# Domain rows through a DRAM scratch row and a broadcast read, in a one-block language-model tower

## The chip, the cores and the metric

The kernel runs on one core of one Trainium2 chip. The metric is the device time of one execution in microseconds (us), and of several executions their median. A core has the engines TensorE (PE in the profile; its weight loads are PEld), VectorE (DVE), ScalarE (ACT), GpSimd (POOL) and SyncE (SP), which here issues DMAs only.

## The reference

8192 tokens (64 x 128) pass through three stages; the model width is 256.

```
base = emb_table[token_ids]                      # rows of 256
dom  = domain_map[token_ids]                     # -1, or a domain 0..7
out  = base + 0.1 * sum_d (dom == d) * ((base @ W_exp[d].T) @ W_proj[d].T)     # 8 domains, 32 features each
h    = out
h    = h + attention(layernorm(h))               # 16 heads of 16, causal, every 4th position, window 128
h    = h + ffn(layernorm(h))                     # (x @ We + be) * max(softmax(x @ Wg + bg)), 8 gates
```

The eight domains lie side by side: W_exp makes 8 x 32 = 256 expert features for every token, and the mask keeps the 32 that belong to the token's domain.

## The kernel before

**Chunks and stages.** The tokens are cut into 32 chunks of 256 tokens, two tiles of 128. A chunk goes through a software pipeline: every engine runs the same loop of steps (`run_steps`, n from -1 to 37), and in step n it does the stages of several chunks, the chunk of a stage being n minus that stage's lag. Lag -1 gathers the embedding rows of the next chunk; lag 0 turns them, makes the expert features and masks them; lag 1 projects them back, adds the residual (`h1`) and normalises; lags 2 to 6 are attention, feed-forward and the store. The order of the work within a step is written out by hand in a function `step` for each engine, and engines meet by semaphores alone.

**TensorE's products.** Each product is made of three fp32r passes (high x high, low x high, high x low): 12 matmuls of 256 columns for a chunk. `features_out` (line 740) writes features on partitions, `tokens_out` (line 751) tokens on partitions; `turn` (line 729) transposes four 128x128 pieces; scores are line 841, and probabilities times values line 860. TensorE's order in a step is: k product, projection back, turns of context, of the second normalisation and of base, v product, `spread_domains`, q product, expert product, output product, turn of the first normalisation, feed-forward, scores, context.

**The domain of a token.** `gather` on GpSimd (line 289) fetches, for each tile, 128 rows of 257 words: 256 embedding values and in the last word the token's domain as an integer. Tokens lie on partitions there. The expert features lie with features on partitions and the 256 tokens of the chunk along the free dimension, so the mask needs a tile `dom_row` in which every partition holds the 256 domains of the chunk. Before, this takes three steps:

- `cast_domains` on GpSimd (line 296) casts the two domain columns to bf16 (`dom_bf`).
- `spread_domains` on TensorE (line 775) multiplies, for each tile, a column of `dom_bf` broadcast to 128 x 128 with an identity in bf16, into one PSUM bank (bank 4, which the feed-forward product uses too).
- `save_domains` on ScalarE (line 393) copies the bank into `dom_row`.

`mask_experts` on VectorE (line 589) then compares `dom_row` with each feature's domain and multiplies by the expert product in PSUM, once for each half of the features. `dom_row`, `base` and the other chunk tiles exist twice and alternate.

**SyncE's queue.** SP first issues the loads of ids, constants and the weights of lag 0. It waits there for the first gather and then issues the other weights (`wq`, `wk`, `wv`, `wo`, `we`, `wg`) and three bias rows (lines 252 to 257). In each step it issues four DMAs that spread k into `k_slots` (line 265, lag 2) and one that stores the output (line 273, lag 6).

Of the kernel before, what the change touches and what calls it, by code (L numbers as in the profile page):

```python
# [5 lines left out]
BF16 = mybir.dt.bfloat16  # L6
# [8 lines left out]
DIM = 256  # L15
# [47 lines left out]
def is_first(c):  # L63

    return c.k == 0
# [13 lines left out]
def build_lm_tower(nc, ids, rows, w_exp, w_proj, wq, wk, wv, wo, bo, wg, bg, we, be,  # L79
                   columns, consts, out):  # L80
    ctx = ExitStack()
    with ctx:
        def sb(name, shape, dt=FP32):
            return ctx.enter_context(nc.sbuf_tensor(name, shape, dt))
# [8 lines left out]
        row_domain = const_sb[:, C_DOMAIN:C_DOMAIN + 2]  # L93
        ident_bf = sb("ident_bf", [128, 128], BF16)
        ones_bf = sb("ones_bf", [128, 128], BF16)
# [30 lines left out]
        id_sb = sb("id_sb", [128, 2 * N_CHUNK], INT32)  # L126
        dom_bf = pair("dom_bf", [128, 2], BF16)
        def four(name, shape, dt=FP32):
# [4 lines left out]
        base_lo = pair("base_lo", [128, HALVES, CHUNK], FP32R)  # L133
        dom_row = pair("dom_row", [128, CHUNK])
        expert_t = pair("expert_t", [128, HALVES, CHUNK])
# [42 lines left out]
        def halves(bank):  # L178
# [10 lines left out]
        ps_ffn = ps[:, 4:6, 0:DIM + N_EXP]  # L189
        ps_dom, ps_expert = ps[:, 4, 0:CHUNK], halves(5)  # L190
        ps_v = halves(6)
# [12 lines left out]
                                                   for n in ("base_in", "k_spread", "out_stored"))  # L204
        dom_cast = sem("dom_cast")

        base_turned, dom_spread, expert_done, tok_done, xn1_turned = (
            sem(n) for n in ("base_turned", "dom_spread", "expert_done", "tok_done", "xn1_turned"))
        q_done, k_done, v_done, ctx_done, ctx_turned, attn_done, xn2_turned, ffn_done = (
# [6 lines left out]
                for n in ("scores_masked", "max_done", "scores_shifted", "exp_done",  # L216
                          "probs_turned"))

        base_hi_saved, dom_saved, expert_hi_saved, xn1_saved, xn1_hi_saved, k_saved, q_saved, v_saved, ctx_hi_saved, xn2_saved, \
            xn2_hi_saved, gate_exp_done = (  # L220
                sem(n) for n in ("base_hi_saved", "dom_saved", "expert_hi_saved", "xn1_saved", "xn1_hi_saved", "k_saved", "q_saved",
                                 "v_saved", "ctx_hi_saved", "xn2_saved", "xn2_hi_saved", "gate_exp_done"))
# [14 lines left out]

        out_by_chunk = out.rearrange("(c t p) f -> c p t f", t=2, p=128)
        block = ctx.enter_context(nc.Block())


        @block.sync
        def _(sp):
# [15 lines left out]
            def spread_k(c):  # L259
# [4 lines left out]
                for i in range(4):  # L264
                    sp.dma_start(k_slots[c.par][i:128:4, i, :, :], k_t[c.par][i:128:4, :, :])\
                      .then_inc(k_spread[c.par], 16)

            def step(chunk_of):
                if (c := chunk_of(2)) is not None:
                    spread_k(c)  # L270
                if (c := chunk_of(LAST_LAG)) is not None:
                    sp.wait_ge(out_saved, 2 * c.k + 2)
                    sp.dma_start(out_by_chunk[c.k], out_sb[c.par][:, :, :]).then_inc(out_stored[c.par], 16)

            run_steps(step)
# [5 lines left out]
        def _(pool):  # L281
            def gather(c):
                if is_first(c):
                    pool.wait_ge(ids_in, 16)
                wait_past(pool, h1_saved, c.k - 1)
                wait_past(pool, dom_cast, c.k - 1)
                for t in range(2):
                    at = 2 * c.k + t
                    pool.indirect_dma_start(base[c.par][:, t, :].bitcast(INT32), None, rows,  # L289
                                            bass.IndirectOffsetOnAxis(id_sb[:, at:at + 1], 0))\  # L290
                        .then_inc(base_in[c.par], 16)

            def cast_domains(c):
                pool.wait_ge(base_in[c.par], 32 * c.pair + 32)
                wait_past(pool, dom_spread, c.k - 1)
                pool.tensor_copy(dom_bf[c.par][:, :], base[c.par][:, :, DIM].bitcast(INT32)).then_inc(dom_cast, 1)

# [55 lines left out]
            def step(chunk_of):  # L353
                if (c := chunk_of(3)) is not None:
                    shift_scores(c, 0)
                    shift_scores(c, 1)
                if (c := chunk_of(0)) is not None:
                    cast_domains(c)
                if (c := chunk_of(1)) is not None:
                    layernorm_scalars(0, c)  # L360
                if (c := chunk_of(1)) is not None:
                    add_output_bias(c)
                if (c := chunk_of(-1)) is not None:
                    gather(c)
                    if is_first(c):
                        clear_spreads(0)
                        clear_spreads(1)
                if (c := chunk_of(0)) is not None:
                    save_expert_lo(c)
                if (c := chunk_of(4)) is not None:  # L370
                    layernorm_scalars(1, c)
# [5 lines left out]
        def _(act):  # L377
# [10 lines left out]
            round_weights(("w_proj",), (w_proj_sb,), s_wproj, 16)  # L388

            def save_domains(c):  # L390
                act.wait_ge(dom_spread, c.k + 1)
                wait_past(act, expert_masked, c.k - 1)
                act.activation(dom_row[c.par][:, :], ps_dom, ACT.Copy).then_inc(dom_saved, 1)

# [68 lines left out]
            def step(chunk_of):  # L463
# [11 lines left out]
                if (c := chunk_of(0)) is not None:  # L475
                    save_domains(c)
                    if is_first(c):
                        round_weights(("wq", "wk", "wv"), (wq_sb, wk_sb, wv_sb), s_qkvw, 16 * 3)
# [27 lines left out]
        def _(dve):  # L506

            dve.wait_ge(s_consts, 16)
            dve.tensor_copy(ident_bf[:, :], ident)
            dve.memset(ones_bf[:, :], 1.0)  # L510
# [72 lines left out]
            def mask_experts(c):  # L583

                dve.wait_ge(expert_done, c.k + 1)
                dve.wait_ge(dom_saved, c.k + 1)
                wait_past(dve, expert_lo_saved, c.k - 1)
# [137 lines left out]
        def _(pe):  # L725
# [40 lines left out]

            def spread_domains(c):

                if is_first(c):
                    pe.wait_ge(s_setup_v, 1)  # L770
                pe.wait_ge(dom_cast, c.k + 1)
                wait_past(pe, dom_saved, c.k)
                wait_past(pe, out_saved, 2 * c.k - 10)
                for t in range(2):
                    last = pe.matmul(ps_dom[:, t * TILE:(t + 1) * TILE],  # L775
                                     dom_bf[c.par][:, t:t + 1].to_broadcast([128, 128]), ident_bf[:, :],
                                     start=True, stop=True)
                last.then_inc(dom_spread, 1)

            def expert_product(c):  # L780
# [104 lines left out]
            def feed_forward(c):  # L885
# [3 lines left out]
                wait_past(pe, out_saved, 2 * c.k)  # L889
                pe.wait_ge(dom_saved, at_most_all(c.k + 6))  # L890
                pe.wait_ge(expert_masked, at_most_all(c.k + 6))
# [22 lines left out]
            def step(chunk_of):  # L914
# [10 lines left out]
                if (c := chunk_of(2)) is not None:  # L925
                    v_product(c)
                if (c := chunk_of(0)) is not None:
                    spread_domains(c)
                if (c := chunk_of(2)) is not None:
# [72 lines left out]
```

## Time and profile before

| what | value |
|---|---|
| time, median of 3 runs | 526.15 us (525.61 to 530.41) |
| the profiled execution's own time | 527.66 us |
| its span, first to last instruction | 525.9 us |
| mean granted clock of TensorE over the span | 0.973 of full speed |
| period of a step in the middle of the run | 14.24 us |

The profile shows one execution. The 1.8 us between its own time and its span lie outside of the instructions. Start times below are us from the start of the span; busy time of an engine is the time in which an instruction of it runs. A difference of two starts on one engine is the price of what lies between them, which for pipelined matmuls is smaller than the duration shown for one.

### The profile page before, as it was taken

To read this page: it belongs to the slowest core of one execution; us is meant where nothing else is said; L and a number is where in the kernel's file an instruction comes from. 1 tells how busy PE (TensorE), PEld (TensorE's weight loads), DVE (VectorE), ACT (ScalarE), POOL (GpSimd) and SP (SyncE) were. 2 spreads that over 40 slices of the span, in tenths; PEclk is the share of its full clock that TensorE was granted. 3 is DMA by queue.
4 is the path that set the end of the run, shared out by engine and by line. 5 is a ranking of instruction groups with operands and counts; after the bars stand their busy time and mean duration, and the time that the engine had idled before them with its cause. 6 is when DMAs were issued, how large, how long until landed. Compare 5 with 4: busy or idle time off the path is not lost.

```text
span 525.9 us, 19543 instructions
## 1 busy us (share of the span) xinstructions
PE 475.6 (90%) x7370; PEld 454.4 (86%) x7370; DVE 416.2 (79%) x1014; ACT 401.0 (76%) x1066; POOL 304.8 (58%) x492
## 2 busy tenths in 40 slices
PE   0556979999999999999999999999999999999773
PEld 0455879999999999999999999999999999998772
DVE  2725478888888898888888888888899888887873
ACT  2226559888988888888888888888888888888731
POOL 7344547567666666665667766666666666743300
PEclk9978879999999999999999999999999999999988
DMA  5110101111122111111111121111111111111111
GB/s 163 26 42 20 43 22 41 51 46 56 59 63 62 62 63 54 55 59 62 43 56 53 59 63 62 62 62 56 50 62 62 55 45 53 58 42 42 43 41 41
DMA packets 20626, 28.42 MB, mean 54 GB/s; under 512 B 4276, under 2 KB 14390, under 8 KB 20534
## 3 DMA queue, kind: packets, MB, share of 16 engines
q1 hardware_dynamic: 17462, 18.75, 10.2%
q0 software_dynamic: 3072, 8.43, 6.0%
q8 instruction: 60, 0.98, 0.8%
q14 instruction: 32, 0.26, 0.2%
HBM read 10.39 MB, written 8.39 MB: 36 GB/s over the span
## 4 chain that ended last, share of the span: by engine, by line
PE 84%; DVE 6%; POOL 4%; ACT 3%; issue 3%; DMA 0%; DVEq 0%; POOLq 0%; ACTq 0%
PE ps L751 34%; PE ps L740 26%; PE ps L729 10%; PE ps L860 6%; PE ps L841 6%; ACT v_diag L453 1%; POOL base L289 1%; PE ps L775 1%; DVE ln_raw L576 1%; POOL v_diag L301 1%; POOL k_slots L300 1%; ACT xn_hi L407 1%; POOL ln_rstd L313 1%; DVE h L601 1%; ACT q_t L440 1%
## 5 line engine op out<-in xcount | busy, mean ns | idle before, releaser
L453 ACT ACTIVATE v_diag<-ps 32x128 f32<-32x128 f32 x512 | 137.0, 267 | 6.0
L400 ACT ACTIVATE xn<-h,ln_shift,ln_rstd 128x256 f32<-128x256 f32 x128 | 70.1, 595 | 32.3 <-POOL ln_shift L320 19.3
L345 POOL TENSOR_TENSOR shifted<-scores,score_max 128x512 f32<-128x512 f32 x64 | 65.9, 1050 | 15.3 <-DVE score_max L622 15.1
L289 POOL DMA_INDIRECT base<-rows,id_sb x64 | 63.9, 998 | 17.2 <-issue 14.2
L329 POOL TENSOR_TENSOR expert_lo<-expert_t,expert_hi 128x512 fp32r<-128x512 f32 x32 | 41.0, 1282 | 54.5 <-ACT expert_hi L412 54.5
L310 POOL TENSOR_TENSOR ln_var<-ln_stat,eps 128x2 f32<-128x2 f32 x64 | 12.3, 192 | 101.9 <-DVE ln_stat L580 101.9
L589 DVE SCALAR_TENSOR_TENSOR expert_t<-dom_row,const_sb,ps 128x256 f32<-128x256 f32 x64 | 27.9, 477 | 31.0 <-PE ps L740 31.0
L576 DVE BATCH_NORM_STATS2 ln_raw<-h 128x6 f32<-128x256 f32 x128 | 48.2, 418 | 2.2
L568 DVE TENSOR_TENSOR xn_lo<-ps,xn_hi 128x512 fp32r<-128x512 f32 x64 | 43.0, 671 | 8.8 <-ACT xn_hi L407 8.8
L616 DVE TENSOR_TENSOR scores<-ps,const_sb 128x512 f32<-128x512 f32 x64 | 41.2, 685 | 10.9 <-PE ps L841 10.9
L313 POOL TENSOR_TENSOR ln_rstd<-ln_var,minus_half 128x2 f32<-128x2 f32 x64 | 45.3, 708 | 5.0
L740 PE MATMUL ps<-xn_hi,wk_hi 128*128 128x256 f32 x128 | 40.2, 314 | 8.0 <-DVE scores L616 6.7
L338 POOL TENSOR_TENSOR h_bo<-h,bo_sb 128x512 f32<-128x512 f32 x32 | 41.6, 1301 | 4.8 <-ACT bo_sb L417 4.8
L729 PE MATMUL ps<-const_sb,xn 128*128 128x128 f32 x256 | 38.9, 275 | 5.2 <-ACT xn L400 3.1
L751 PE MATMUL ps<-w_proj_hi,expert_hi 128*128 128x256 f32 x128 | 37.6, 293 | 5.6 <-POOL expert_lo L329 5.6
L740 PE MATMUL ps<-base_hi,w_exp_hi 128*128 128x256 f32 x128 | 37.4, 292 | 4.5 <-DVE base_lo L568 4.5
L629 DVE STREAM_TRANSPOSE probs_t<-probs 128x512 f32<-128x512 f32 x64 | 41.4, 684 | 0.0
L407 ACT ACTIVATE ctx_hi<-ps 128x512 fp32r<-128x512 f32 x32 | 19.2, 601 | 28.7 <-PE ps L729 28.6
L751 PE MATMUL ps<-wf_hi,xn_hi 128*128 128x264 f32 x128 | 39.7, 310 | 1.4 <-DVE xn_lo L568 1.4
L407 ACT ACTIVATE xn_hi<-ps 128x512 fp32r<-128x512 f32 x64 | 38.1, 595 | 3.3 <-PE ps L729 2.3
L622 DVE TENSOR_REDUCE score_max<-scores 128x16 f32<-128x512 f32 x64 | 40.6, 675 | 0.0
L860 PEld LDWEIGHTS ps<-v_diag,probs_t 128*32 128x32 f32 x2048 | 32.2, 108 | 8.4 <-issue 8.3
(121 smaller groups left out, 1768.9 us busy)
## 6 DMA issues: line engine op xcount, KB each, us to landing
k_slots<-k_t SPq DMA_DIRECT2D x128, 64.0 KB, 1.9
out<-out_sb SPq DMA_DIRECT2D x32, 256.0 KB, 2.4
base<-rows,id_sb POOLq DMA_INDIRECT x64, 2.8
w_exp_sb<-w_exp SPq DMA_DIRECT2D x1, 256.0 KB, 2.9
w_proj_sb<-w_proj SPq DMA_DIRECT2D x1, 256.0 KB, 3.1
wq_sb<-wq SPq DMA_DIRECT2D x1, 256.0 KB, 2.9
wk_sb<-wk SPq DMA_DIRECT2D x1, 256.0 KB, 3.2
wv_sb<-wv SPq DMA_DIRECT2D x1, 256.0 KB, 4.4
```

The costliest lines, as they stand in the source:

```text
L289: pool.indirect_dma_start(base[c.par][:, t, :].bitcast(INT32), None, rows, bass.IndirectOffsetOnAxis(id_sb[:, at:at + 1], 0))\
L313: pool.tensor_tensor(L["rstd"][p][:, :], L["var"][p][:, :], minus_half[:, :], ALU.pow)\
L345: pool.tensor_tensor(shifted[j][:, :, :], scores[j][:, :, :], score_max[j][:, :].unsqueeze(2).to_broadcast([128, 16, BLOCK]), ALU.subtract ...
L400: last = act.activation(dst[p][:, t, :], src[:, t, :], ACT.Identity, scale=L["rstd"][p][:, t:t + 1], bias=L["shift"][p][:, t:t + 1])
L407: act.activation(hi[c.par][:, :, :], psum, ACT.Copy).then_inc(saved, 1)
L453: last = act.activation(v_diag[c.par][32 * g:32 * g + 32, b, u, :, :, 0:D_HEAD], ps_v[32 * b:32 * b + 32, :, 64 * u:64 * u + 64] .rearrang ...
L568: dve.tensor_tensor(lo[c.par][:, :, :], psum, hi[c.par][:, :, :].bitcast(FP32), ALU.subtract)\
L576: last = dve.bn_stats(L["raw"][p][:, t, :], src[:, t, :])
L729: last = pe.transpose(dst[:, a, t * TILE:(t + 1) * TILE], src[:, t, a * 128:(a + 1) * 128], ident)
L740: last = pe.matmul(dst[:, m, :], w[:, a, m * 128:(m + 1) * 128], src[:, a, :], start=(a == 0 and n == 0), stop=(a == HALVES - 1 and n == 2))
L751: last = pe.matmul(dst[:, t, :], src[:, a, t * TILE:(t + 1) * TILE], w[:, a, :], start=(a == 0 and n == 0), stop=(a == HALVES - 1 and n == 2))
L860: last = pe.matmul(ps_ctx[32 * b:32 * b + 32, t, 4 * i:4 * i + 4, :], probs_t[c.par][b % 2][:, 4 * (2 * t + b // 2) + i, :], v_diag[c.par] ...
```

## The change

The cast, the two products and the PSUM copy are taken out, with `dom_bf`, `ident_bf`, their semaphores and the waits on them. SP issues two DMAs in their place, for each chunk:

- `domains_out`, the last thing of step n for chunk n+1: it waits for both gathers of the chunk and writes the 256 domain words, which lie on 128 partitions, 2 words each, to one row (1 KB) of a DRAM scratch tensor, a row for each chunk.
- `domains_in`, the first thing of step n for chunk n: it waits for that write and for the mask of the chunk before the last, and reads the row back to all 128 partitions of `dom_row` (128 x 1 KB). `dom_row` is now an integer tile.

`mask_experts` waits for the read instead of the copy; `gather` waits for the write of the chunk that had the buffer before instead of its cast.

```diff
-        dom_row = pair("dom_row", [128, CHUNK])
+        dom_row = pair("dom_row", [128, CHUNK], INT32)
...
+        dom_chunk = nc.dram_tensor("dom_bounce", (N_CHUNK, CHUNK), INT32, kind="Internal").ap()
+        dom_rows = dom_chunk.rearrange("c (t p) -> c p t", t=2)
...
+            def domains_out(c):
+                sp.wait_ge(base_in[c.par], 32 * c.pair + 32)
+                sp.dma_start(dom_rows[c.k], base[c.par][:, :, DIM].bitcast(INT32),
+                             allow_slow_non_contiguous=True).then_inc(dom_out[c.par], 16)
+
+            def domains_in(c):
+                sp.wait_ge(dom_out[c.par], 16 * c.pair + 16)
+                wait_past(sp, expert_masked, c.k - 1)
+                sp.dma_start(dom_row[c.par][:, :], dom_chunk[c.k:c.k + 1, :].to_broadcast([128, CHUNK]))\
+                  .then_inc(dom_in[c.par], 16)
+
             def step(chunk_of):
+                if (c := chunk_of(0)) is not None:
+                    domains_in(c)
                 if (c := chunk_of(2)) is not None:
                     spread_k(c)
                 if (c := chunk_of(LAST_LAG)) is not None:
                     sp.wait_ge(out_saved, 2 * c.k + 2)
                     sp.dma_start(out_by_chunk[c.k], out_sb[c.par][:, :, :]).then_inc(out_stored[c.par], 16)
+                if (c := chunk_of(-1)) is not None:
+                    domains_out(c)
...
-                wait_past(pool, dom_cast, c.k - 1)
+                wait_past(pool, dom_out[c.par], 16 * c.pair)
...
-            def cast_domains(c):
-                pool.wait_ge(base_in[c.par], 32 * c.pair + 32)
-                wait_past(pool, dom_spread, c.k - 1)
-                pool.tensor_copy(dom_bf[c.par][:, :], base[c.par][:, :, DIM].bitcast(INT32)).then_inc(dom_cast, 1)
...
-            def save_domains(c):
-                act.wait_ge(dom_spread, c.k + 1)
-                wait_past(act, expert_masked, c.k - 1)
-                act.activation(dom_row[c.par][:, :], ps_dom, ACT.Copy).then_inc(dom_saved, 1)
...
-            dve.tensor_copy(ident_bf[:, :], ident)
...
-                dve.wait_ge(dom_saved, c.k + 1)
+                dve.wait_ge(dom_in[c.par], 16 * c.pair + 16)
...
-            def spread_domains(c):
-
-                if is_first(c):
-                    pe.wait_ge(s_setup_v, 1)
-                pe.wait_ge(dom_cast, c.k + 1)
-                wait_past(pe, dom_saved, c.k)
-                wait_past(pe, out_saved, 2 * c.k - 10)
-                for t in range(2):
-                    last = pe.matmul(ps_dom[:, t * TILE:(t + 1) * TILE],
-                                     dom_bf[c.par][:, t:t + 1].to_broadcast([128, 128]), ident_bf[:, :],
-                                     start=True, stop=True)
-                last.then_inc(dom_spread, 1)
...
-                pe.wait_ge(dom_saved, at_most_all(c.k + 6))
...
-                if (c := chunk_of(0)) is not None:
-                    spread_domains(c)
```

## Rows read from the trace of the kernel before

**Rows 1.** The page, busy time: us, share of the span, instructions.
```profile
PE 475.6 (90%) x7370; PEld 454.4 (86%) x7370; DVE 416.2 (79%) x1014; ACT 401.0 (76%) x1066; POOL 304.8 (58%) x492
```
**Rows 2.** Windows: stretch, length, busy us of each engine, granted clock, DMA.
```profile
64.00:80.00 16.00, 13.17 (x187) 12.78 (x171) 10.13 (x18) 9.75 (x27) 7.40 (x11) 0.79 0.10 33
...
200.00:250.00 50.00, 49.72 (x751) 48.09 (x751) 44.20 (x107) 42.45 (x111) 32.05 (x53) 1.00 0.18 60
```
**Rows 3.** Waits of PE from 60 to 460 us: total, times, longest.
```profile
PE ps L740 <- DVE scores L616: 2.8, 1, 2.8
```
**Rows 4.** Timeline of PE, 257.8 to 262.4: start, duration, engine, line, instruction.
```profile
257.90 0.28 PE L751 MATMUL ps<-w_proj_hi,expert_hi 128*128 128x256 f32 x1
258.02 0.28 PE L751 MATMUL ps<-w_proj_lo,expert_hi 128*128 128x256 f32 x1
...
261.91 0.28 PE L751 MATMUL ps<-wv_hi,xn_lo 128*128 128x256 f32 x1
262.03 0.29 PE L775 MATMUL ps<-ident_bf,dom_bf 128*128 128x128 bf16 x2
262.12 0.36 PE L740 MATMUL ps<-xn_hi,wq_hi 128*128 128x256 f32 x1
262.32 0.28 PE L740 MATMUL ps<-xn_lo,wq_hi 128*128 128x256 f32 x1
```
**Rows 5.** The three removed steps by line: duration min/median/max in ns, first and last start.
```profile
L775 PE MATMUL ps<-ident_bf,dom_bf x64: 219/224/314, 13.5 to 462.4; 128*128 128x128 bf16 x64
...
L393 ACT ACTIVATE dom_row<-ps x32: 378/394/399, 13.9 to 462.8; 128x256 f32<-128x256 f32 x32
...
L296 POOL CAST dom_bf<-base x32: 181/186/644, 13.2 to 459.7; 128x2 bf16<-128x2 int32 x32
```
**Rows 6.** Timelines of POOL, SP, DVE and PE, 251 to 269 us.
```profile
251.85 0.95 POOL L289 DMA_INDIRECT base<-rows,id_sb  x1 [0.30 <-issue]
...
259.24 2.37 SPq L265 DMA_DIRECT2D k_slots<-k_t  x4
...
265.24 0.87 DVE L589 SCALAR_TENSOR_TENSOR expert_t<-dom_row,const_sb,ps 128x256 f32<-128x256 f32 x2 [0.53 <-PE ps L740]
...
268.44 0.83 PE L841 MATMUL ps<-k_slots,q_t 64*32 64x128 f32 x40
```
**Rows 7.** DMA issues: queue, count, KB of one, median us from issue to landing.
```profile
k_slots<-k_t SPq DMA_DIRECT2D x128, 64.0 KB, 1.9
out<-out_sb SPq DMA_DIRECT2D x32, 256.0 KB, 2.4
base<-rows,id_sb POOLq DMA_INDIRECT x64, 2.8
w_exp_sb<-w_exp SPq DMA_DIRECT2D x1, 256.0 KB, 2.9
...
wf_sb<-wg SPq DMA_DIRECT2D x1, 8.0 KB, 4.4
```
**Rows 8.** The chain that ended last, in order of time: start, us, what.
```profile
13.49 0.37 PE ps L775 x2
...
16.57 0.04 DVE expert_t L589
...
26.64 2.88 PE ps L740 x12
...
76.62 0.13 PE ps L775 x2
```
**Rows 9.** Timelines of SP, POOL and PE, 11 to 47 us.
```profile
11.43 0.25 SPq L257 DMA_DIRECT2D bias_row<-bg  x1
...
34.45 2.43 SPq L265 DMA_DIRECT2D k_slots<-k_t  x4
...
35.20 0.95 POOL L289 DMA_INDIRECT base<-rows,id_sb  x1 [0.30 <-issue]
...
46.70 1.16 PE L841 MATMUL ps<-k_slots,q_t 64*32 64x128 f32 x64
```

More of the change, by code:

```diff
@@ L93, in build_lm_tower @@
         row_domain = const_sb[:, C_DOMAIN:C_DOMAIN + 2]
-        ident_bf = sb("ident_bf", [128, 128], BF16)
         ones_bf = sb("ones_bf", [128, 128], BF16)
@@ L126, in build_lm_tower @@
         id_sb = sb("id_sb", [128, 2 * N_CHUNK], INT32)
-        dom_bf = pair("dom_bf", [128, 2], BF16)
         def four(name, shape, dt=FP32):
@@ L189, in build_lm_tower @@
         ps_ffn = ps[:, 4:6, 0:DIM + N_EXP]
-        ps_dom, ps_expert = ps[:, 4, 0:CHUNK], halves(5)
+        ps_expert = halves(5)
         ps_v = halves(6)
@@ L204, in build_lm_tower @@
                                                    for n in ("base_in", "k_spread", "out_stored"))
-        dom_cast = sem("dom_cast")
-        base_turned, dom_spread, expert_done, tok_done, xn1_turned = (
-            sem(n) for n in ("base_turned", "dom_spread", "expert_done", "tok_done", "xn1_turned"))
+        dom_out, dom_in = ([sem(f"{n}{p}") for p in range(2)] for n in ("dom_out", "dom_in"))
+        base_turned, expert_done, tok_done, xn1_turned = (
+            sem(n) for n in ("base_turned", "expert_done", "tok_done", "xn1_turned"))
         q_done, k_done, v_done, ctx_done, ctx_turned, attn_done, xn2_turned, ffn_done = (
@@ L217, in build_lm_tower @@
                           "probs_turned"))
-        base_hi_saved, dom_saved, expert_hi_saved, xn1_saved, xn1_hi_saved, k_saved, q_saved, v_saved, ctx_hi_saved, xn2_saved, \
+        base_hi_saved, expert_hi_saved, xn1_saved, xn1_hi_saved, k_saved, q_saved, v_saved, ctx_hi_saved, xn2_saved, \
             xn2_hi_saved, gate_exp_done = (
-                sem(n) for n in ("base_hi_saved", "dom_saved", "expert_hi_saved", "xn1_saved", "xn1_hi_saved", "k_saved", "q_saved",
+                sem(n) for n in ("base_hi_saved", "expert_hi_saved", "xn1_saved", "xn1_hi_saved", "k_saved", "q_saved",
                                  "v_saved", "ctx_hi_saved", "xn2_saved", "xn2_hi_saved", "gate_exp_done"))
@@ L356, in step @@
                     shift_scores(c, 1)
-                if (c := chunk_of(0)) is not None:
-                    cast_domains(c)
                 if (c := chunk_of(1)) is not None:
@@ L475, in step @@
                 if (c := chunk_of(0)) is not None:
-                    save_domains(c)
                     if is_first(c):
@@ L926, in step @@
                     v_product(c)
-                if (c := chunk_of(0)) is not None:
-                    spread_domains(c)
                 if (c := chunk_of(2)) is not None:
```

## The prediction, made before the changed kernel ran

> **What bounds the kernel now.** I read the page's busy times first: TensorE is busy for 90% of the span, VectorE for 79%, ScalarE for 76% [rows 1]. A share over the whole span mixes stages, so the windows come next. From 64 to 80 us PE works 13.17 of 16 us and its mean granted clock is 0.79; in the middle it works 49.72 of 50 us at clock 1.00 [rows 2]. So there are two regimes: a start in which the first chunks pass from engine to engine, and a dense stretch in which PE never stops. The waits of PE from 60 to 460 us bear this out: the largest is one single wait of 2.8 us [rows 3]. In the dense stretch an edit is worth what it takes out of PE's order of work, and work taken from ScalarE or GpSimd is worth nothing. In the start an edit is worth what it does to the chain of waits, and there the mask of chunk 0 is a link [rows 8].
>
> **What leaves PE in the dense stretch.** Between the last matmul of the v product and the second of the q product lie 262.32 - 261.91 = 0.41 us [rows 4]: 0.12 to the pair of domain products, 0.09 for the pair, and 0.20 from the first to the second q matmul. Where one product of this kind follows another with nothing between, as the projection after the k product, first and second are 0.12 apart [rows 4]. So I put the extra 0.08 down to the switch from the bf16 pair, not to the q product. Without the pair the same stretch is 2 x 0.12 = 0.24, and 0.41 - 0.24 = 0.17 us are saved for each chunk. Bounds: 0.09 if the slow first matmul stays, 0.17 if it goes; I take 0.17, since the slow first matmul is missing exactly where nothing foreign stands ahead. The durations of one, 224 ns [rows 5], are no price: the pair is pipelined.
>
> By the Trainium skill ("TensorE: Matmul & The Clock Gate", section "Wait — 56ns, not 53.3ns?") two back-to-back bf16 matmuls of 128 columns start about 56 ns apart at full clock, which as an estimate makes 0.11 us for the pair and 28 x 0.11 = 3.1 us in all. The rows show the pair at 0.09 and the switch behind it besides, so the sum goes by the rows.
>
> How many chunks gain? The first pair in the dense run that stands on the chain is chunk 4's, at 76.62 [rows 8]; the last pair starts at 462.4 [rows 5]. That is chunks 4 to 31, 28 of them: 28 x 0.17 = 4.8 us; by the lower bound 28 x 0.09 = 2.5. The pairs of chunks 1 to 3 run while PE waits for others, and their removal is worth nothing.
>
> Who is late next? VectorE waits 0.53 us for the expert product before every mask [rows 6], so it has room for 0.17 there; from that product on, PE's own order is unchanged, and with it the distance to the other waits of VectorE. Nothing else becomes the bound.
>
> **The copy and the cast.** 32 copies of 394 ns leave ScalarE and 32 casts of some 186 ns leave GpSimd [rows 5], about 12.6 and 6 us of work. Neither engine bounds the dense stretch, so I cost this at nothing. The cover is PE's full window [rows 2]; without it, ScalarE would give back up to 0.39 us for each chunk.
>
> **What SP gets, in the dense stretch.** The gather of the next chunk is issued at 251.85 and lands 2.8 us later [rows 6, 7], at 254.65. There SP, which has nothing else to do until k is ready at 259.24 [rows 6], issues the write. No row shows a transfer of 256 words of 4 bytes. The nearest are 1.9 (the k spread), 2.4 (the store, into DRAM) and 4.4 us (the 8 KB gate weights, small pieces behind a full queue) [rows 7]. At 2.4 the write lands at 257.1 and the read is issued. The read (128 KB) lies between the k spread of 64 KB, 1.9, and a weight of 256 KB, 2.9 [rows 7]; by bytes 2.2. So `dom_row` is there at 259.3, and the mask of that chunk starts at 265.24 [rows 6]: 5.9 us to spare, 3.2 even with 4.4 and 2.9. Behind the waiting SP stand the four k spreads. They become ready at 259.24, when SP has issued the read (257.1 and one issue of 0.6, a quarter of 2.37 [rows 6]), and so start as before. Their last one is issued 1.8 later and lands at 262.9, and the scores want it at 268.44 [rows 6]: 5.5 us of cover. Both are free here, and the gather's new wait is for a write one period old.
>
> **What SP gets, at the start.** Here the write is not free. SP's first `domains_out` stands behind nine loads, the last issued at 11.43 for 0.25 [rows 9], so it goes out at 11.7. It lands between 13.6 (1.9, an idle queue) and 16.1 (4.4, as the gate weights did on this very queue) [rows 7]. I take 15.5, near the long end, because the gate weights ahead of it land at 14.6 and it comes behind them. The read then takes 1.9 to 2.9, I take 2.2: `dom_row` is there at 17.7 (15.5 to 19.0). Before, the mask of chunk 0 starts at 16.57, fed by the domain products at 13.49, which had kept the expert product waiting [rows 8]; that product can now begin earlier, but the mask will wait for the read. So the mask is 17.7 - 16.57 = 1.1 us later (1.1 earlier to 2.4 later). From the mask to the expert product of chunk 1 at 26.64 [rows 8] VectorE works without a pause (weight splits, bias splits, first residual, statistics), so the whole shift goes on to the end.
>
> One more place: `domains_out` of chunk 2 must wait for a gather issued at 35.20, landing at 38.0, and the read for the write, until 40.4; behind them stands the first k spread, which went out at 34.45 [rows 9]. It now starts at 41.0 and has landed by 41.0 + 1.8 + 1.9 = 44.7, ahead of the first scores at 46.70 [rows 9]. Cost nothing; if the write took over 4.4 there, the excess would show.
>
> **Sum.** -4.8 + 1.1 = -3.7 us. On the profiled execution: 527.66 - 3.7 = 524.0. That execution is 1.5 above the median of the runs, so on the median: 526.15 - 3.7 = 522.4 us. With both unknowns at their ends: -4.8 - 1.1 = -5.9 (520.3) to -2.5 + 2.4 = -0.1 (526.0).
>
> **Rivals.** About 1% (5.3 us, so 520.9 and 531.4) is what a measurement of this kernel can tell from no change.
>
> *More than forecast.* The first write is not held by the loads, and the mask of chunk 0 starts early: 520.3, as above. For it: the pair at 13.49 stops being a link. Against it: the queue ahead is full.
>
> *Slower, at the start.* The first write or read is held so long that the start eats the gain: `dom_row` later than 16.57 + 4.8 = 21.4, that is, write and read together over 9.7 us from 11.7, where the rows make 3.8 to 7.3. Two us beyond that point gives 528.2.
>
> *Slower, in every chunk.* The write of single words is much dearer than any transfer here, and `dom_row` comes after the expert product. The point is a write of 265.24 - 2.2 - 254.65 = 8.4 us. At 10.4 every mask of the dense stretch is 2.0 late: 28 x 2.0 - 4.8 = +51, 577 us. Against it: no landing above 4.4 in the rows. The Trainium skill ("DMA: Bandwidth & Descriptors", section "Rules for kernel authors") speaks for it: a strided last dimension costs one descriptor for each element, here 256. No row of before shows such a write.
>
> *No gain.* The 0.17 is swallowed by a wait that now ends last, or the q product keeps all its time: 526.15 + 1.1 = 527.3. Against it: VectorE's 0.53 [rows 6].
>
> **How the numbers follow.** Forecast 0.50 (own range 520.3 to 526.0), more than forecast 0.20, slower at the start 0.12, slower in every chunk 0.08, no gain 0.10. Faster by over 1%: 0.20 and a twentieth from the forecast's low end, 0.25. Slower by over 1%: 0.08 and the far end of the slow start, 0.11. The rest, 0.64, is within 1%. The range 519.0 to 528.0 leaves out the dear write (0.08), the worse half of the slow start (0.06) and some 0.04 below.
>
> **What would show it.** Right: the period of a step falls from 14.24 to about 14.07 us; the second q matmul starts 0.24 us after the last v matmul; no mask after the first few waits for the DMA; the first mask starts near 17.7 and waits for `dom_row`. Wrong: masks or scores waiting for a DMA in the middle of the run; a first q matmul still 0.20 long; a write of over 8 us; a start that ends earlier than before.

## The result and the profile after

The changed kernel takes 664.74 us (median of 4 runs, 660.67 to 668.25) against 526.42 us, a ratio of 1.261 with a 95% interval of 1.250 to 1.271. It is 138.3 us slower, where the forecast was 522.4 us and the range ended at 528.0. A run's time is the median of all its executions, and its ratio leaves out one that lies over 1.5% above the fastest of the same kernel.

The page of the changed kernel, profiled at 662.37 us with a span of 660.0. The lines are busy time, the packets of all DMAs, the queue that brings the engines their instructions (packets, MB, share of 16 engines), the chain by engine, and one DMA issue with its us to landing.

```profile
PE 510.0 (77%) x7306; PEld 480.5 (73%) x7306; DVE 417.3 (63%) x1013; ACT 393.5 (60%) x1034; POOL 299.5 (45%) x460
...
DMA packets 33936, 32.62 MB, mean 49 GB/s; under 512 B 13493, under 2 KB 27703, under 8 KB 33847
...
q8 instruction: 59, 0.97, 1.3%
...
PE 53%; issue 21%; DVE 10%; DMA 7%; another core or an unknown queue 3%; POOL 3%; ACT 1%; SPq 1%; DVEq 0%; POOLq 0%; ACTq 0%
...
dom_row<-dom_bounce SPq DMA_DIRECT2D x32, 128.0 KB, 5.3
```

TensorE has lost its dense stretch: 77% busy where [rows 1] has 90%. The chain that set the end is now only about half PE's; "issue", where an engine waits for nothing that the profile shows, has 21%, and DMA 7%. Between the two profiled executions TensorE's idle time grows by 99.7 us (660.0 - 510.0 against 525.9 - 475.6) and its busy time by 34.4, with 64 matmuls fewer: its mean granted clock is 0.922 where it was 0.973. The windows say the same (columns as in [rows 2], and 200 to 250 answers to the row there):

```profile
200.00:250.00 50.00, 44.69 (x685) 42.25 (x684) 37.34 (x89) 35.06 (x94) 25.21 (x41) 0.98 0.21 57
...
300.00:350.00 50.00, 38.86 (x629) 36.55 (x630) 33.81 (x82) 29.97 (x80) 22.77 (x35) 0.97 0.23 59
```

The two longest entries of TensorE's waits over the whole run (total, times, longest):

```profile
PE ps L849 <- issue: 29.6, 9, 5.8
PE ps L753 <- DVE expert_t L591: 28.8, 11, 3.8
```

Line 753 waits here, as the projection, for a late mask. Line 849 is the context product, which stops with no releaser shown. From 60 to 460 us the kernel before has 0.6 us in two such stops there, and no wait for a mask.

What SP waited for:

```profile
SPq L277 <- DMA dom_bounce<-base: 245.1, 28, 10.9
SPq L271 <- DMA base<-rows,id_sb: 143.9, 28, 13.7
```

The first line is the write: 245.1 / 28 = 8.8 us each, after an issue of 0.37. From the issue of the write to that of the read it is 9.0 us in the median of the 32 chunks, never under 8.3. The words themselves are gone long before: in the trace's DMA packets the 256 words, and 16 more packets of 4 bytes with them, have all moved 1.1 us after the issue in the median, so nearly 8 us pass between the last packet and the completion that SP waits for. The second line is harmless: SP is early and waits for the gather. One chunk in the timelines of POOL, SP and DVE, which answers to [rows 6]:

```profile
318.83 0.95 POOL L305 DMA_INDIRECT base<-rows,id_sb  x1 [0.30 <-issue]
...
321.65 0.36 SPq L271 DMA_DIRECT2D dom_bounce<-base  x1
330.84 0.33 SPq L277 DMA_DIRECT2D dom_row<-dom_bounce  x1
331.27 4.70 SPq L266 DMA_DIRECT2D k_slots<-k_t  x4
...
335.73 0.87 DVE L591 SCALAR_TENSOR_TENSOR expert_t<-dom_row,const_sb,ps 128x256 f32<-128x256 int32 x2 [4.29 <-issue]
```

The gather lands at 321.6, the write takes 9.2 us, the read about 4.9, and the mask then starts after 4.29 us of idle time on VectorE. The profile calls the releaser "issue"; what ends there is the read. So the path from the landed gather to the mask is 14.1 us long, where the kernel before leaves 10.6. The four k spreads behind the read take 4.70 us to issue in this step, against 2.37 in [rows 6].

Not every mask waits for its read. The idle time of VectorE before the masks, by what ended it (us, times):

```profile
  issue: 55.8, 15
  PE ps L742: 15.5, 13
  DMA dom_row<-dom_bounce: 14.0, 1
```

The first line, 3.7 us each, and the last, the first mask, are waits for the read: these masks start 4.4 to 6.0 us after its issue. Before 13 masks the expert product ended last.

### The profile page after: what moved, and what is told of

Its sections match the earlier page's. It is cut to its first block, busy times and chain, and to the rows that moved or that the text cites. A ratio compares the mean times of both kernels' runs of the same rounds, so it can differ in the third digit from the quotient of the medians.

```text
span 660.0 us, 19320 instructions
## 1 busy us (share of the span) xinstructions
PE 510.0 (77%) x7306; PEld 480.5 (73%) x7306; DVE 417.3 (63%) x1013; ACT 393.5 (60%) x1034; POOL 299.5 (45%) x460
## 2 busy tenths in 40 slices
DMA packets 33936, 32.62 MB, mean 49 GB/s; under 512 B 13493, under 2 KB 27703, under 8 KB 33847
## 3 DMA queue, kind: packets, MB, share of 16 engines
q1 hardware_dynamic: 30774, 22.98, 13.5%
## 4 chain that ended last, share of the span: by engine, by line
PE 53%; issue 21%; DVE 10%; DMA 7%; another core or an unknown queue 3%; POOL 3%; ACT 1%; SPq 1%; DVEq 0%; POOLq 0%; ACTq 0%
PE ps L753 21%; PE ps L742 17%; PE ps L731 6%; PE ps L830 5%; PE ps L849 4%; DMA dom_bounce<-base 3%; DMA dom_row<-dom_bounce 2%; DMA base<-rows,id_sb 2%; DVE ln_raw L578 1%; DVE scores L618 1%; DVE h L603 1%; DVE expert_t L591 1%; DVE score_max L624 1%; POOL base L305 1%
## 5 line engine op out<-in xcount | busy, mean ns | idle before, releaser
L433 ACT ACTIVATE k_t<-ps,columns_sb 128x256 f32<-128x256 f32 x64 | 26.9, 471 | 95.7 <-PE ps L742 75.9
L591 DVE SCALAR_TENSOR_TENSOR expert_t<-dom_row,const_sb,ps 128x256 f32<-128x256 int32 x64 | 27.9, 478 | 85.4 <-issue 55.8
L849 PE MATMUL ps<-v_diag,probs_t 128*32 128x68 f32 x2048 | 43.7, 234 | 29.7 <-issue 29.6
L849 PEld LDWEIGHTS ps<-v_diag,probs_t 128*32 128x32 f32 x2048 | 35.9, 115 | 38.3 <-issue 38.0
L603 DVE SCALAR_TENSOR_TENSOR h<-ps,base 128x512 f32<-128x512 f32 x32 | 22.0, 688 | 53.4 <-PE ps L753 33.8
L742 PE MATMUL ps<-xn_hi,wk_hi 128*128 128x256 f32 x128 | 44.1, 345 | 11.4 <-issue 6.5
L753 PE MATMUL ps<-w_proj_hi,expert_hi 128*128 128x256 f32 x128 | 40.7, 318 | 13.2 <-POOL expert_lo L340 13.2
L753 PEld LDWEIGHTS ps<-wf_hi,xn_hi 128*128 128x128 f32 x128 | 25.8, 201 | 32.8 <-issue 31.1
L830 PE MATMUL ps<-k_slots,q_t 64*32 64x128 f32 x2048 | 39.7, 289 | 9.3 <-issue 6.5
L742 PE MATMUL ps<-base_hi,w_exp_hi 128*128 128x256 f32 x128 | 38.5, 301 | 10.6 <-DVE base_lo L570 10.6
```

The source lines that it names most:

```text
L742: last = pe.matmul(dst[:, m, :], w[:, a, m * 128:(m + 1) * 128], src[:, a, :], start=(a == 0 and n == 0), stop=(a == HALVES - 1 and n == 2))
L753: last = pe.matmul(dst[:, t, :], src[:, a, t * TILE:(t + 1) * TILE], w[:, a, :], start=(a == 0 and n == 0), stop=(a == HALVES - 1 and n == 2))
L830: last = pe.matmul(ps_scores[j][32 * g:32 * g + 32, m:m + 4, :], q_t[c.par][rows, u // 2, cols], k_slots[c.par][rows, :, u // 2, cols], st ...
L849: last = pe.matmul(ps_ctx[32 * b:32 * b + 32, t, 4 * i:4 * i + 4, :], probs_t[c.par][b % 2][:, 4 * (2 * t + b // 2) + i, :], v_diag[c.par] ...
```

## The experiments

Three theories stood against each other. A: the 256 single words are dear to write, and while they are under way they hold other transfers, TensorE's instructions among them. B: only the length of write and read ahead of the mask costs. C: the broadcast read is the dear part. Every run is compared with runs of the kernel before on the same chip.

**e1: the write alone, unread, in the kernel before.**

```diff
+            def domains_out(c):
+                sp.wait_ge(base_in[c.par], 32 * c.pair + 32)
+                sp.dma_start(dom_rows[c.k], base[c.par][:, :, DIM].bitcast(INT32), ...)
+                sp.wait_ge(dom_out[c.par], 16 * c.pair + 16)
```

> The kernel before, with its cast, products and copy, plus the word-by-word write of every chunk's domains to DRAM, which nobody reads; SP waits for each write at once, so its length shows. Theory A (the 256 single words are dear by themselves, and while they are under way they hold other transfers too, those that bring TensorE its instructions among them): SP waits some 8.5 us for each write, TensorE stands still in places with no releaser shown, and the time is 545 to 610 us. Theory B (only the length of write and read ahead of the mask costs): the same 8.5 us, but the k spreads have 5.5 us of cover, so 526 us within 1%. Theory C (the broadcast read is the dear part): 526 us within 1%, write about 2.4 us.

Measured: 584.85 us, ratio 1.108 (1.104 to 1.113). Nobody reads what is written, and it still costs 58 us. Waits of PE over the whole run, the instruction queue, and one write with SP's next issue:

```profile
PE ps L872 <- issue: 14.4, 6, 4.2
...
PE ps L853 <- issue: 9.4, 7, 3.8
PE ps L752 <- issue: 8.8, 3, 4.4
```
```profile
q8 instruction: 60, 0.98, 1.3%
```
```profile
265.36 0.37 SPq L273 DMA_DIRECT2D dom_bounce<-base  x1
273.28 2.13 SPq L268 DMA_DIRECT2D k_slots<-k_t  x2
```

From the write to SP's next issue it is 7.9 us, here and in the median; in the step shown, the k that is spread next had been ready for 3 us. None of the PE waits is in [rows 3]; only at the context product, line 872 here, has the kernel before a like wait, of 0.6 us. Line 853 is the scores and may wait for the k spreads, which SP now issues late, so a part of the 58 us can be that delay; lines 872 and 752, a product by `features_out`, take nothing from SP's queue in the dense stretch. Theory B falls in so far as it says that nothing else is touched.

**e2: the same order, waits and read, but the write as one piece from one partition.** It leaves the true domains out: the row holds embedding words.

```diff
-                sp.dma_start(dom_rows[c.k], base[c.par][:, :, DIM].bitcast(INT32),
-                             allow_slow_non_contiguous=True).then_inc(dom_out[c.par], 16)
+                sp.dma_start(dom_chunk[c.k:c.k + 1, :], base[c.par][0:1, 0, 0:DIM].bitcast(INT32)).then_inc(dom_out[c.par], 16)
```

> The changed kernel with the write as one piece of 1 KB from one partition; it leaves the true domains out (the row holds embedding words, so no token is masked in). Order, waits and read are the same. Theory A: the write is counted after 2 to 3 us, the read after 2 to 3 instead of 5.3, TensorE has no waits without a releaser, 520 to 528 us. Theory B: 520 to 528 us too, the read may stay at 5.3. Theory C: the read stays at 5.3 and is felt; 540 us or more.

Measured: 525.71 us, ratio 0.999 (0.996 to 1.001). SP's wait for the write, and the read's landing:

```profile
SPq L276 <- DMA dom_bounce<-base: 27.8, 32, 3.4
```
```profile
dom_row<-dom_bounce SPq DMA_DIRECT2D x32, 128.0 KB, 2.9
```

The write falls to 27.8 / 32 = 0.9 us of waiting, and the read, which was not edited, from 5.3 to 2.9. The whole loss is gone with the single words. Theory C falls: 128 partitions read one row in 2.9 us.

**e3: the whole domain path one step earlier.** Four `base` tiles, gather two chunks ahead; SP reads the row back after the k spread and the store.

```diff
+                if (c := chunk_of(-1)) is not None:
+                    domains_in(c)
+                if (c := chunk_of(-2)) is not None:
+                    domains_out(c)
```

> The changed kernel with the whole domain path one step (some 14 us) earlier: four base tiles, gather two chunks ahead, and SP reads the row back after the k spread and the store. The result is the reference's. No mask can wait for its row any more. Theory A: the stalls of TensorE without a releaser stay, 540 to 610 us. Theory B: 518 to 526 us, below the kernel before. Theory C: as B.

Measured: 542.05 us, ratio 1.030 (1.024 to 1.035). With 14 us more room 122.7 of the 138.3 us come back. This is not the share of the path ahead of the mask alone: the stops of the context product fall too, from 29.6 to 9.1 us, and the mean granted clock is 0.965 instead of 0.922. And it stays slower than before. The first mask is late, at 22.98; by chunk 6 this leaves 3.5 us. The other 12 come later, where no mask waits for its row. A piece of PE's and SP's timelines, a window behind it (columns as in [rows 2]), and the instruction queue:

```profile
259.10 0.36 SPq L272 DMA_DIRECT2D dom_bounce<-base  x1
...
261.31 1.14 PE L850 MATMUL ps<-v_diag,probs_t 128*32 128x68 f32 x60
266.79 0.47 PE L850 MATMUL ps<-v_diag,probs_t 128*32 128x68 f32 x4 [4.35 <-issue]
```
```profile
266.00:272.00 6.00, 5.21 (x26) 5.04 (x27) 2.17 (x6) 0.84 (x2) 0.00 (x0) 0.50 0.00 0
```
```profile
q8 instruction: 59, 0.97, 1.3%
```

PE stops for 4.35 us after 60 of the 64 matmuls of a context product. All waits of that product stand ahead of its first matmul, so no semaphore holds the 61st. The stop begins 3.3 us after a write's issue at 259.10 and ends 7.7 us after it, while such a write is under way by the lengths measured here (7.9 and 9.0). Behind the stop the granted clock is 0.50, the 1.2 GHz level, and the matmuls of the k product start 0.21 us apart instead of the 0.12 of [rows 4]: a stop costs more than its own length.

The instruction queue moves as many packets as before, but in the trace one takes 1.9 us on the mean where it took 1.2 in the kernel before. Here those that start within 9 us of a write's issue take 2.4, those that start clear of a write 1.25; in e5, whose write is short, the two are 1.25 and 1.1. One packet of 16 KB runs from 262.15 to 265.69 us, inside the stop that ends at 266.79. The changed kernel has eight stops of over 3.5 us without a releaser after 100 us; in each of the eight an instruction packet lands, 0.3 to 3.2 us before the stop ends. That PE stood still for want of instructions is inferred from this; no row names the engine whose instructions a packet held.

**e4: the row turned on VectorE, written as 8 pieces of 128 bytes.**

```diff
+            def turn_domains(c):
+                dve.wait_ge(base_in[c.par], 32 * c.pair + 32)
+                wait_past(dve, dom_out[c.par], 16 * c.pair)
+                for t in range(2):
+                    last = dve.transpose(dom_t[c.par][:, t, :], base[c.par][:, t, ROW - 32:ROW].bitcast(INT32))
+                last.then_inc(dom_turned, 1)
...
-                sp.dma_start(dom_rows[c.k], base[c.par][:, :, DIM].bitcast(INT32), ...)
+                sp.dma_start(dom_rows[c.k], dom_t[c.par][31:128:32, :, :])
```

> The changed kernel, but VectorE turns the domain columns in 32x32 blocks first, and the row is written as 8 pieces of 128 bytes instead of 256 words; the result is the reference's. Two transposes of 128x32 are added to VectorE for each chunk, some 0.2 us. Theory A: write 2 to 3 us, 519 to 527 us. Theory B: the same if the write is short. Theory C (read dear, 5.3 us): 254.65 + 0.5 + 2.4 + 5.3 = 262.9 is still ahead of the mask at 265.2 in the kernel before's clock, so 520 to 530, but the read's landing stays at 5.3.

Measured: 525.29 us, ratio 0.998 (0.996 to 1.001), and with it the whole loss is gone. Issues of SP, PE from the v product to the q product, and the first mask, from the timelines:

```profile
253.73 0.58 SPq L273 DMA_DIRECT2D dom_bounce<-dom_t  x1
255.38 0.32 SPq L278 DMA_DIRECT2D dom_row<-dom_bounce  x1
...
260.40 0.28 PE L763 MATMUL ps<-wv_hi,xn_lo 128*128 128x256 f32 x1
260.51 0.28 PE L752 MATMUL ps<-xn_hi,wq_hi 128*128 128x256 f32 x1
260.63 0.28 PE L752 MATMUL ps<-xn_lo,wq_hi 128*128 128x256 f32 x1
...
17.84 0.87 DVE L599 SCALAR_TENSOR_TENSOR expert_t<-dom_row,const_sb,ps 128x256 f32<-128x256 int32 x2 [6.99 <-DMA dom_row<-dom_bounce]
```

The write takes 1.65 us, the second q matmul starts 0.23 us after the last v matmul (0.41 in [rows 4]), an undisturbed step takes 14.09 us (14.24 before), and the first mask starts at 17.84. This is close to the kernel that the prediction had priced; it has two transposes more on VectorE for each chunk.

**e5, e6, e9, e10, e11: what makes single words dear.** All are the kernel before with an unread write, as e1, and a 1 KB load after it as a mark. Only the number of words and their places differ:

```diff
-        dom_chunk = nc.dram_tensor("dom_bounce", (N_CHUNK, CHUNK), INT32, kind="Internal").ap()
-        dom_rows = dom_chunk.rearrange("c (t p) -> c p t", t=2)
+        dom_chunk = nc.dram_tensor("dom_bounce", (N_CHUNK, CHUNK, 256), INT32, kind="Internal").ap()    # e5; e11: 16, e10: 4
+        dom_rows = dom_chunk[:, :, 0].rearrange("c (t p) -> c p t", t=2)
...
+                sp.dma_start(dom_rows[c.k][:, 0:1], base[c.par][:, 0:1, DIM].bitcast(INT32), ...)           # e6
+                sp.dma_start(dom_rows[c.k][0:16, 0:1], base[c.par][0:16, 0:1, DIM].bitcast(INT32), ...)     # e9
```

> As e1 (the kernel before plus an unread write of 256 single words), but every word goes to a place of its own, 1 KB from the next, instead of all into one KB. After each write SP issues a 1 KB load as a mark, so that the write's length shows between two issues. Theory A1 (single words are dear because they fall into one KB of DRAM and are served one after the other there): write 2 to 3.5 us, time 526 to 535 us. Theory A2 (each single word is dear wherever it goes): write 8 to 10 us and 570 to 600 us, as e1.

> As e1, but only the 128 words of the first tile are written for each chunk, into one KB; with the mark after each write. Theory A1 and A2 both make the length follow the number of words: about half of what 256 words take beyond a fixed 2 us, so 5 to 6 us, and 530 to 560 us. If the price is one for the whole transfer (a slow completion, whatever it holds): 8.5 us and the 585 us of e1.

> As e6 (the kernel before plus an unread write and a mark), but only 16 words of 16 partitions are written for each chunk, side by side in 64 bytes. e6 took 8.0 us for 128 words in 512 bytes and the changed kernel 9.0 for 256 in 1 KB, so the length does not follow the number of words. Theory N (words near each other wait for each other, and stretches of 64 bytes go side by side; 16 words make the 8 us, some 0.5 us each): the write takes 7 to 8.5 us with 16 words too, and the time is 550 to 585 us. Theory M (the whole row is one block in which all words queue, some 60 ns each): 16 words take 2 to 3 us, 526 to 530 us.

> As e5 (256 words, unread, with a mark), but the words lie 16 bytes apart instead of 1 KB. Theory N: four words fall into 64 bytes, 2 to 3.5 us. Theory M: a row's 256 words lie in 4 KB; 2.4 us if the block is 512 bytes, 8 or more if it is 4 KB or larger. Time 526 to 530 us wherever the write is under 4 us.

> As e10 with the words 64 bytes apart. Theory N: one word for each 64 bytes, as in e5, 2.0 us, 526 to 528 us. Theory M: 2 us if the block is 512 bytes, more if it is larger.

Landing of the write in e5, e9, e10 and e11 (queue, count, KB, median us to landing), and SP's wait for it in e6:

```profile
dom_bounce<-base SPq DMA_DIRECT2D x32, 1.0 KB, 2.0
```
```profile
dom_bounce<-base SPq DMA_DIRECT2D x32, 0.1 KB, 1.4
```
```profile
dom_bounce<-base SPq DMA_DIRECT2D x32, 1.0 KB, 2.6
```
```profile
dom_bounce<-base SPq DMA_DIRECT2D x32, 1.0 KB, 1.8
```
```profile
SPq L279 <- DMA dom_bounce<-base: 219.8, 29, 8.9
```

The write's length in the table is from its issue to SP's next one, in the median.

| run | words, distance | words within 512 bytes | write, median us | time, us | ratio (95%) |
|---|---|---|---|---|---|
| changed kernel | 256, side by side | 128 | 9.0 | 664.74 | 1.261 (1.250 to 1.271) |
| e1, no mark | 256, side by side | 128 | 7.9 | 584.85 | 1.108 (1.104 to 1.113) |
| e6 | 128, side by side | 128 | 8.0 | 581.68 | 1.104 (1.099 to 1.109) |
| e10 | 256, 16 bytes | 32 | 2.6 | 525.37 | 0.997 (0.995 to 0.999) |
| e9 | 16, side by side | 16 | 1.4 | 525.44 | 0.996 (0.993 to 0.999) |
| e11 | 256, 64 bytes | 8 | 1.9 | 526.7 | 1.000 (0.997 to 1.003) |
| e5 | 256, 1 KB | 1 | 2.0 | 527.13 | 1.002 (1.000 to 1.004) |

256 single words are not dear: 1 KB apart they land in 2.0 us, and TensorE's waits are nearly those of before. They are dear side by side. So A2, the price for each word wherever it goes, falls with e5. e6 is far from half of e1 and close to its second case, one price for a transfer whatever it holds; the short writes of e5 and e9 rule that price out. Theory N, which I then formed from e6, falls with e9: 16 words in 64 bytes take 1.4 us, not 8. What is left is theory M with a block of 512 bytes or near it.

The fair partner of e6 is e1, in the same kernel: twice the words in twice the space take no longer, 7.9 us against 8.0. What orders all seven rows is the number of words that share 512 bytes; from 32 to 128 of them the price of one is (8.0 - 2.6) / 96 = 0.06 us, an estimate. No run varied the size of the stretch by itself. With 1 KB e1 would have twice the words of e6 in a stretch, and with 64 bytes e9 as many as e6; neither fits. With 256 bytes e9 and e10 would be level, and they take 1.4 and 2.6 us; but e9 writes 16 words in all, so 256 is not excluded.

The time is not in the packets: by the trace those of e5 have moved 1.1 us after the issue, as those of the changed kernel, and what differs is the time from there to the completion, under 1 us against nearly 8.

**e7: the word-by-word write stays, the read fetches 128 different rows.**

```diff
-                sp.dma_start(dom_row[c.par][:, :], dom_chunk[c.k:c.k + 1, :].to_broadcast([128, CHUNK]))\
+                sp.dma_start(dom_row[c.par][:, :], rows[128 * c.k:128 * c.k + 128, 0:CHUNK])\
```

> The changed kernel, but the read fetches 128 different rows of 1 KB of the embedding table instead of one row 128 times; it leaves the true domains out (no token is masked in). The word-by-word write and the wait for it stay. Theory A (the write hurts what runs beside it, the read is slow because the row or the engines are still busy): write 8.5 to 10 us; if the engines are held the read stays near 5 us and the time above 640 us; if it is the row, the read falls to 2.2 to 3 us and the time to 600 to 640 us. Theory C (one row for 128 partitions is slow to read): read 2.2 to 3 us as well, but then e2 and e4 should have shown 5.3, and they showed 2.8 and 2.9.

Measured: 625.99 us, ratio 1.187 (1.183 to 1.192).

```profile
dom_row<-rows SPq DMA_DIRECT2D x32, 128.0 KB, 3.8
```

The read falls from 5.3 to 3.8 us, not to 2.9, and the time by 38.7 us. The time is that of the second case, the read lies between the two. This fits a delay of which a part belongs to the row just written and a part to anything behind such a write; but the run also reads 128 rows where the other read one, and no run reads 128 rows behind a short write, so the division is not shown. The kernel leaves the true domains out.

**e8 and e12: the short write with a better start.** e8 puts chunk 0's write ahead of the weight loads and its read among them. e12 also loads the output and feed-forward weights first and makes the turn the last thing of VectorE's step.

```diff
+            domains_out(Chunk(0))
+            (wo, we, wg loads)
+            domains_in(Chunk(0))
+            (wq, wk, wv loads)
```

> e4 with one more move: the write and the read of chunk 0 go out ahead of and among the weight loads, instead of behind all nine of them (the write before the q weights, the read before the output weights). The result is the reference's. In e4 the first mask started at 17.8 us, 1.2 later than before. Here the expert product ends near 13.2 and the row should be there by 13 to 14: the first mask 4 us earlier than in e4, and 521 to 522.5 us, about 1% below the kernel before. If the start is bound by something else by then (bias splits, output weights), 523 to 525.

> e8 with two moves at the start: the output and feed-forward weights are loaded ahead of the q, k and v weights (in e8 the bias products of TensorE waited for the gate weights until 16.7 us and VectorE's bias splits for those products until 20.3), and VectorE turns the domain columns as the last thing of a step, so that the first steps do not hold the weight splits for the gather. The result is the reference's. The start should be 1 to 2.5 us shorter than in e8: 522 to 523.5 us. If the start is bound elsewhere: 524.5 as e8.

Measured: e8 524.47 us, ratio 0.997 (0.995 to 0.999); e12 522.81 us, ratio 0.992 (0.988 to 0.995). First mask of e8, and of e12:

```profile
15.16 0.87 DVE L601 SCALAR_TENSOR_TENSOR expert_t<-dom_row,const_sb,ps 128x256 f32<-128x256 int32 x2 [4.05 <-DMA dom_row<-dom_bounce]
```
```profile
15.17 0.87 DVE L601 SCALAR_TENSOR_TENSOR expert_t<-dom_row,const_sb,ps 128x256 f32<-128x256 int32 x2 [4.26 <-DMA dom_row<-dom_bounce]
```

The mask is 2.7 us earlier than in e4, not 4, and e8 missed the 521 to 522.5 us expected for that; it fell into the range for a start that is bound elsewhere. Its chain of waits has the load of the gate weights in it, ahead of the bias products:

```profile
12.04 4.63 DMA wf_sb<-wg
```

e12, which moves that load forward, is within its expectation and the fastest of all the kernels here, 0.8% below the kernel before. Which of its two moves gives the gain was not tried.

## Why the prediction was wrong

**The step that failed** is the price of the write in "What SP gets, in the dense stretch": "No row shows a transfer of 256 words of 4 bytes. The nearest are 1.9, 2.4 and 4.4 us", and then "At 2.4 the write lands". It took 9.0. The rows that I called nearest write long pieces, or write into SBUF; none puts many small pieces side by side into DRAM. The bound of 4.4 was no bound from above at all. Words 16 bytes apart and more land in 1.9 to 2.6 us, near the 2.4 that I took; side by side they do not.

By the Trainium skill ("DMA: Bandwidth & Descriptors", section "Specifications") a transfer below 512 B makes the DMA engine read, modify and write. The runs show that size alone is not what costs: the single words of e5 are as small and land in 2.0 us. Whether that read-modify-write is what makes neighbours wait is not shown here. By the Trainium skill ("DMA: Bandwidth & Descriptors", section "Rules for kernel authors"), cited ahead of the run, a strided last dimension takes one descriptor for each element. The profile of the changed kernel agrees, with 13493 - 4276 = 9217 more packets under 512 B than before, 288 for each chunk, of which the words are 256. It is not their number that costs: e5 has as many words.

**The read** was put at 2.2 us and took 5.3. With a short write it takes 2.8 (e4) to 2.9 (e2), so some 0.6 of the miss is a read dearer than its bytes, and the rest comes only behind the write of single words.

**The point of decision was right.** The rival "slower, in every chunk" put it at a write of 8.4 us. With the measured prices its own sum gives 254.65 + 9.0 + 5.3 = 268.95, 3.7 us after 265.24, 28 x 3.7 - 4.8 = 99 us, or 625. The size of one wait is right, the 3.7 us that 15 masks wait for the read; the number is not, since before 13 others the expert product ended last. I gave it 0.08 because nothing in the rows was as long as its point, and let the range leave it out.

**The cost that no rival had** is what the write does to work beside it. e3, where no mask but the first waits for its row, is still 15.6 us above the kernel before, and e1, with the write unread, 58 above. In the changed kernel TensorE stops for 29.6 us at the context product alone, as long as it waits for masks, and the lower clock behind such stops is in the 34.4 us more that it is busy. The costs overlap and cannot be added: the sum's 99 and the 58 of e1 are more than 138.3. How they divide was not settled.

**TensorE's step was right**, and e4 shows it: 0.23 us for the stretch (forecast 0.24), 14.09 us for a plain step (14.07). The switch behind the bf16 pair was the cause of the slow first q matmul, and it went with the pair. **The start was right for a short write in its sum, by two misses that cancel**: the first mask of e4 starts at 17.84 for 17.7, but the read went out at 14.82 and not at 15.5, and took 3.0 us and not 2.2. In the changed kernel the write of chunk 0 took 8.6 us, and its mask came at 25.0.

**The term that was mis-sized** even so is 28 x 0.17 = 4.8 us. With the short write and the start 1.2 us late that should give 522.4 to 523; e4 has 525.29. From the fourth mask after 62 us, 25 steps take 357.9 us before and 356.1 in e4: 1.8 less, where the plain steps alone make 25 x 0.15 = 3.8. Before, 3 of these steps are over 0.2 us longer than a plain one; in e4 there are 6, with 3.3 us of excess against 1.3. In the three longest of e4, PE stops for 0.5 to 0.6 us inside the context product. Why there are more of them stays open; the 4 MB more that the reads move are a candidate. The kernels with a short write and the read point the same way, without a run that changes the read alone: e2, e8 and e12 have 4 such steps each, and e5, e9, e10 and e11, which have no such read, 1 or 2.

**ScalarE and GpSimd**: the copies and casts taken off them gave nothing back, as costed: e4's undisturbed step is PE's order alone.

## What to carry to other kernels

A DMA is priced by where its pieces land, not by its bytes or their count alone: if the trace has no write of small pieces side by side into DRAM, no row bounds it from above, and the range must reach to the point at which its cover ends. Turn the data on an engine first, so that the pieces are long: two transposes of 0.3 us together took a write from 9.0 to 1.65 us. And such a write is not hidden by moving it earlier alone (e3): other transfers are slow beside it, the engines' instructions, it seems, among them.

## What the runs showed of the hardware that was not expected

- In the kernel before, 128 words of 4 bytes written side by side into DRAM from 128 partitions take 8.0 us (e6) and 256 take 7.9 (e1; 9.0 in the changed kernel), 16 take 1.4 (e9); 256 words 16 bytes apart take 2.6 (e10) and 64 bytes or 1 KB apart 1.9 to 2.0 (e11, e5). The packets have moved after 1.1 us in the dear case and in the cheap one.
- Behind such a write a read of 128 KB takes 5.3 us from the row just written and 3.8 us from other rows, against 2.8 to 2.9 behind a write in long pieces (e4, e2).
- In e3 the instruction queue's packets that start within 9 us of such a write's issue take 2.4 us each on the mean, those clear of one 1.25; TensorE stops in the middle of a run of matmuls that waits for no semaphore, for 4.35 us in the stretch shown, and its granted clock behind the stop is 0.50.
